# Logit sums in PSUM and fp8 source one-hots in a graph kernel

### Which function is being tuned?

```python
N_NODES = 3125                      # edge list: 103125 entries, loops included
for _ in range(2):                  # layer 0
    x = segment_sum(w[:, None] * x[c], r, N_NODES)
...
gate = silu(edge_attr @ W1.T + b1) @ W2.T + b2          # layer 1
adapt_logit = sum(emb[z[src]] * (emb[z[dst]] @ adaptW.T), axis=-1, keepdims=True)
gate = gate + adapt_logit
msg = gate * h[dst] * (cw * mj)[:, None]
agg = segment_sum(msg, src, N) / clip(segment_sum(mj, src, N), 1e-8)
x = layernorm(h + agg) * gamma + beta
```

### What does the change do?

Five things. The logit sum and its scaled form are written to PSUM, in the unused end of the octet's first gather bank, in place of the SBUF tile `adcw`. ScalarE copies the source one-hots from `hot` (bf16, lane-major) to fp8, slot-major, into one buffer beside the transposed ones. One store a batch takes both to HBM, 1.5 KB per partition and group where there were two of 1 KB. The message stage loads that in one piece of 192 KB per group in place of 256 KB, and its scatter takes the fp8 one-hots as they lie. VectorE waits for ScalarE's copy, and no longer for a store, before it overwrites `hot`; ScalarE waits for the common store. `adj_s` moves into another region.

```diff
+HOTW = 3 * GROUP * LANES // 2
...
-        hot_s = ones_w.bitcast(BF16)[:, :, 0:GROUP * LANES].rearrange("p u (l s) -> p u l s", s=GROUP)
+        hot_s = ones_w.bitcast(F8)[:, :, 0:GROUP * LANES].rearrange("p u (s l) -> p u s l", s=GROUP)
...
+        def adcw_ps(m):
+
+            at = 512 * (4 + m % 2 * 2) + GROUP * GW + 4
+            return banks[:, at:at + 4 * GROUP].rearrange("p (i s) -> p i s", i=2)
...
-            def store_hot(it, k):
-
-                n, of = groups_of(it, k)
-                hold(S["hot_made"], n + of)
-                sp.dma_start(ones_dram[...][:, :, 0:GROUP * LANES], hot[...]).then_inc(hot_stored[k], 16)
-
-            def store_turned(it, k):
+            def store_made(it, k):
 
                 n, of = groups_of(it, k)
                 hold(S["adj_copied"], batch_of(it, k) + 1)
                 sp.dma_start(adj_dram[...], adj_s[:, k, 0:of * PAIR_G, :]).then_inc(adj_stored[k], 16)
                 hold(S["turn_copied"], n + of)
-                sp.dma_start(ones_dram[...][:, :, GROUP * LANES:], turned_pair[:, k, 0:of, :]).then_inc(turned_stored[k], 16)
+                hold(S["hot_copied"], batch_of(it, k) + 1)
+                sp.dma_start(ones_dram[:, bass.ds(n * HOTW, of * HOTW)].rearrange("p (u c) -> p u c", u=of),
+                             wide_pair[:, k, 0:of, :]).then_inc(wide_stored[k], 16)
...
             def shadow(it, k):
 
                 n, of = groups_of(it, k)
+                act.wait_ge(S["hot_made"], n + of)
+                wait(act, wide_stored[k], 16 * (it - LAG))
+                act.nop(nofuse=True)
+                nc.scalar.activation(wide_s[:, k, 0:of, 0:GROUP * LANES].rearrange("p u (s l) -> p u s l", s=GROUP),
+                                     hot[:, 2 * k:2 * k + of, 0, :, :].rearrange("p u l s -> p u s l"), ACT.Copy, saturate=False).then_inc(S["hot_copied"], 1)
                 act.wait_ge(S["adj_done"], n + of)
                 wait(act, adj_stored[k], 16 * (it - LAG))
                 nc.scalar.activation(adj_s[...], counts_ps[...], ACT.Copy).then_inc(S["adj_copied"], 1)
-                wait(act, turned_stored[k], 16 * (it - LAG))
                 for p in range(of):
                     act.wait_ge(S["turn_done"], n + p + 1)
                     act.nop(nofuse=True)
-                    nc.scalar.activation(turned_s[:, k, p, :], turned_ps(p), ACT.Copy, saturate=False).then_inc(S["turn_copied"], 1)
+                    nc.scalar.activation(wide_s[:, k, p, GROUP * LANES:], turned_ps(p), ACT.Copy, saturate=False).then_inc(S["turn_copied"], 1)
...
@@ scatter
-                            last = nc.tensor.matmul(couple_ps(q)[:, t % 2, :, :], hot_s[:, u, :, t], mine, ...)
+                            last = nc.tensor.matmul(couple_ps(q)[:, t % 2, :, :], hot_s[:, u, t, :], mine, ...)
...
@@ make_hots
-                wait(dve, hot_stored[k], 16 * (it - LAG))
+                wait(dve, S["hot_copied"], batch_of(it, k) - RING + 1)
...
@@ make_msg
-                V.tensor_reduce(adcw[:, v, 0, 0:of], prod[:, v, 0:of, :], AX.X, ALU.add).then_inc(S["added"], 1)
+                V.tensor_reduce(adcw_ps(m)[:, 0, 0:of], prod[:, v, 0:of, :], AX.X, ALU.add).then_inc(S["added"], 1)
...
-                V.tensor_tensor(adcw[:, v, 1, 0:of], adcw[:, v, 0, 0:of], recs[:, :, FEAT], ALU.mult).then_inc(S["adcw_made"], 1)
+                V.tensor_tensor(adcw_ps(m)[:, 1, 0:of], adcw_ps(m)[:, 0, 0:of], recs[:, :, FEAT], ALU.mult).then_inc(S["adcw_made"], 1)
...
                 V.tensor_tensor(gated_r[:, v, 0:of, 0:FEAT], recs[:, :, 0:FEAT],
-                                adcw[:, v, 1, 0:of].rearrange("p (s o) -> p s o", o=1).to_broadcast([LANES, of, FEAT]), ALU.add).then_inc(S["gated_made"], 1)
+                                adcw_ps(m)[:, 1, 0:of].rearrange("p (s o) -> p s o", o=1).to_broadcast([LANES, of, FEAT]), ALU.add).then_inc(S["gated_made"], 1)
```

More of the change, by code:

```diff
@@ L132, in build @@
         adj_dram = dram("adj_dram", (LANES, ALL * PAIR_G * LANES), BF16)
-        ones_dram = dram("ones_dram", (LANES, ALL * 2 * GROUP * LANES), BF16)
+        ones_dram = dram("ones_dram", (LANES, ALL * HOTW), BF16)
         emb_dram = dram("emb_dram", (TYPES, 2 * EMB))
@@ L173, in build @@
         adj_words = 2 * PAIR_G * LANES // 2
-        turned_words = 2 * 2 * GROUP * LANES // 4
-        edges_or_nodes = sb("edges_or_nodes", [LANES, 2 * turn_words + RING * (adj_words + turned_words)])
+        wide_words = 2 * HOTW // 2
+        edges_or_nodes = sb("edges_or_nodes", [LANES, 2 * turn_words + RING * wide_words])
         edge_f = edges_or_nodes[:, 0:4 * CHUNKS].rearrange("p (i t) -> p i t", i=4)
         kspan = edges_or_nodes[:, 0:2 * turn_words].rearrange("p (u q c) -> p u q c", u=2, c=KEYW)
[L178 to L181, removed]
+        hot_words = TURN_G * GROUP * LANES
+        assert hot_words + RING * adj_words <= 2 * NB * TW
+        adj_s = keys_or_work[:, hot_words:hot_words + RING * adj_words].bitcast(BF16).rearrange("p (k q l) -> p k q l", k=RING, l=LANES)
+        wide_s, wide_pair = [edges_or_nodes[:, 2 * turn_words:].bitcast(dt).rearrange("p (k u c) -> p k u c", k=RING, u=2) for dt in (F8, BF16)]
         h_sb = edges_or_nodes[0:L, 0:NB * FEAT].rearrange("p (b f) -> p b f", f=FEAT)
@@ L286, in build @@
         rec_s = carve(LANES, BUFS * GROUP * REC).rearrange("p (u s c) -> p u s c", u=BUFS, s=GROUP)
-        ones_w = carve(LANES, BUFS * GROUP * LANES).rearrange("p (u c) -> p u c", u=BUFS)
+        ones_w = carve(LANES, BUFS * HOTW // 2).rearrange("p (u c) -> p u c", u=BUFS)
         ones_pair = ones_w.bitcast(BF16)
-        hot_s = ones_w.bitcast(BF16)[:, :, 0:GROUP * LANES].rearrange("p u (l s) -> p u l s", s=GROUP)
-        hot_t = ones_w.bitcast(F8)[:, :, 2 * GROUP * LANES:].rearrange("p u (a s l) -> p u a s l", a=2, s=GROUP)
+        hot_s = ones_w.bitcast(F8)[:, :, 0:GROUP * LANES].rearrange("p u (s l) -> p u s l", s=GROUP)
+        hot_t = ones_w.bitcast(F8)[:, :, GROUP * LANES:].rearrange("p u (a s l) -> p u a s l", a=2, s=GROUP)
         part = carve(LANES, PARTS * 2 * GROUP * 3 * AW // 2, BF16).rearrange("p (u s j f) -> p u s j f", u=PARTS, s=2 * GROUP, j=3)
@@ L325, in build @@
             couple_done couple_read rest_made prod_made added over_summed acc_step step late_made late_done
-            ostep dstep root_arg root_done parts_made hot_made adj_done adj_copied turn_done turn_copied col_done many_made ends_in
+            ostep dstep root_arg root_done parts_made hot_made adj_done adj_copied hot_copied turn_done turn_copied col_done many_made ends_in
             ends_stored otab_made otab_stored over_blank over_in over_hot over_counts over_adj over_used
@@ L335, in build @@
         kspan_in = [sem(f"kspan_in{u}") for u in range(2)]
-        hot_stored = [sem(f"hot_stored{k}") for k in range(RING)]
         adj_stored = [sem(f"adj_stored{k}") for k in range(RING)]
-        turned_stored = [sem(f"turned_stored{k}") for k in range(RING)]
+        wide_stored = [sem(f"wide_stored{k}") for k in range(RING)]
         col_in = [sem(f"col_in{k}") for k in range(COLS)]
@@ L493, in load_keys @@
                 sp.dma_start(kspan[:, odd, 0:groups, :], by_group_of[:, bass.ds((it - LAG) * TURN_G, groups), FEAT + 1:GROUP * REC]).then_inc(kspan_in[odd], 16)
-            def store_hot(it, k):
-                n, of = groups_of(it, k)
-                hold(S["hot_made"], n + of)
-                sp.dma_start(ones_dram[:, bass.ds(n * 2 * GROUP * LANES, of * 2 * GROUP * LANES)].rearrange("p (u c) -> p u c", u=of)[:, :, 0:GROUP * LANES],
-                             hot[:, 2 * k:2 * k + of, 0, :, :].rearrange("p u l s -> p u (l s)")).then_inc(hot_stored[k], 16)
-            def store_turned(it, k):
+            def store_made(it, k):
                 n, of = groups_of(it, k)
@@ L508, in store_turned @@
                 hold(S["turn_copied"], n + of)
-                sp.dma_start(ones_dram[:, bass.ds(n * 2 * GROUP * LANES, of * 2 * GROUP * LANES)].rearrange("p (u c) -> p u c", u=of)[:, :, GROUP * LANES:],
-                             turned_pair[:, k, 0:of, :]).then_inc(turned_stored[k], 16)
+                hold(S["hot_copied"], batch_of(it, k) + 1)
+                sp.dma_start(ones_dram[:, bass.ds(n * HOTW, of * HOTW)].rearrange("p (u c) -> p u c", u=of),
+                             wide_pair[:, k, 0:of, :]).then_inc(wide_stored[k], 16)
             def feed(it, k, odd, times):
@@ L518, in feed @@
                     load_batch(k, it * (RING * BE) + k * BE)
[L519 to L522, removed]
+                of = shadowed(it, k, 5)
+                if of:
+                    store_made(*of)
             turns(sp, feed)
@@ L539, in _ @@
                 else:
[L540 to L543, removed]
+                    store_made(*shadowed(it, k, 5))
                 if m == 3:
@@ L572, in _ @@
             sp.wait_ge(S["col_done"], 2 * NB)
-            all_landed(sp, hot_stored)
-            all_landed(sp, turned_stored)
+            all_landed(sp, wide_stored)
```

(10 more changed lines are left out.)

### What did one profiled run look like?

How to read it: one execution, slowest core, us unless ns; L and a number is a source line. 1 busy time by engine, 2 the same in 40 slices (tenths; PEclk the granted TensorE clock), 3 DMA queues, 4 the chain that set the end, 5 groups by cost and what they waited for, 6 DMA issues and landing times. The chain is left out here.

```text
span 1916.8 us, 63914 instructions
## 1 busy us (share of the span) xinstructions
PE 1465.2 (76%) x21084; PEld 1204.5 (63%) x21084; DVE 1586.0 (83%) x6467; ACT 940.4 (49%) x2119; POOL 1181.3 (62%) x1191
## 2 busy tenths in 40 slices
PE   5877878788888888888887864768377777777770
PEld 4645666666666666666666653768366666666670
DVE  9788999989999999999999991230699999999996
ACT  0234666566566566565565652420155555555550
POOL 6377777777777777777777777100155555555550
PEclk9999888877777777778778776989699999999995
DMA  6697665566665665656666649946388888888860
GB/s 229 215 317 241 183 201 179 177 190 178 190 192 164 193 194 170 197 178 175 194 177 185 189 153 321 342 138 252 123 242 242 244 245 242 246 243 246 245 197 13
DMA packets 340944, 395.08 MB, mean 206 GB/s; under 512 B 48680, under 2 KB 286906, under 8 KB 340788
## 3 DMA queue, kind: packets, MB, share of 16 engines
q1 hardware_dynamic: 306468, 336.94, 57.9%
q10 hardware_dynamic: 7200, 33.95, 4.8%
q0 software_dynamic: 27120, 22.03, 3.9%
HBM read 230.09 MB, written 162.64 MB: 205 GB/s over the span
## 5 line engine op out<-in xcount | busy, mean ns | idle before, releaser
L659 POOL DMA_INDIRECT records<-rec_r,pos_r x810 | 844.9, 1043 | 286.1 <-issue 237.6
L737 ACT ACTIVATE edges_or_nodes<-banks 128x1024 fp8e4<-128x1024 bf16 x325 | 314.7, 1020 | 32.2 <-DMA ones_dram<-edges_or_nodes 20.1
L913 PEld LDWEIGHTS banks<-keys_or_work 128*128 128x128 bf16 x1300 | 137.3, 122 | 261.4 <-DVE keys_or_work L1287 251.9
L1287 DVE TENSOR_TENSOR keys_or_work<-iota_g,kcur 128x1024 bf16<-128x1024 bf16 x325 | 210.3, 688 | 110.1 <-DMA ones_dram<-keys_or_work 92.1
L913 PE MATMUL banks<-keys_or_work 128*128 128x128 bf16 x1300 | 181.3, 297 | 156.0 <-DVE keys_or_work L1287 155.8
L1002 PE MATMUL banks<-arena 125*128 125x81 bf16 x3900 | 260.2, 200 | 45.6 <-DVE meta_or_parts L1443 44.7
L1209 DVE SCALAR_TENSOR_TENSOR same<-brow_r,room_r,earlier 128x128 bf16<-128x128 f16 x810 | 276.0, 341 | 0.0
L674 POOL TENSOR_TENSOR room_or_got<-room_or_got 128x256 f32<-128x256 f32 (+1 forms) x163 | 118.4, 726 | 238.5 <-ACT room_or_got L788 238.5
L732 ACT ACTIVATE edges_or_nodes<-banks 128x512 bf16<-128x512 f32 (+1 forms) x163 | 96.5, 592 | 344.0 <-DMA adj_dram<-edges_or_nodes 286.3
L921 PE MATMUL banks<-ident,keys_or_work 128*128 128x128 bf16 x2600 | 238.7, 264 | 30.0 <-ACT edges_or_nodes L737 29.8
L1005 PE MATMUL banks<-arena 125*128 125x32 bf16 x3900 | 250.9, 178 | 0.0
(11 more groups left out here) (198 smaller groups left out, 2672.6 us busy)
## 6 DMA issues: line engine op xcount, KB each, us to landing
arena<-ones_dram SPq DMA_DIRECT2D x325, 256.0 KB, 3.1
ones_dram<-keys_or_work SPq DMA_DIRECT2D x162, 256.0 KB
ones_dram<-edges_or_nodes SPq DMA_DIRECT2D x162, 256.0 KB
records<-blank ACTq DMA_DIRECT2D x50, 663.0 KB, 8.8
arena<-records SPq DMA_DIRECT2D x325, 102.0 KB, 3.3
arena<-adj_dram SPq DMA_DIRECT2D x39, 832.0 KB, 7.7
brow_r<-bucket_dram SPq DMA_DIRECT2D x162, 160.0 KB
edges_or_nodes<-records SPq DMA_DIRECT2D x54, 465.0 KB
```

The costliest lines, as they stand in the source:

```text
L659: pool.indirect_dma_start(reach, bass.IndirectOffsetOnAxis(ap=pos_r[:, r, c:c + 1], axis=0), rec_r[:, r, c, :], None).then_inc(stored[r], 16)
L737: nc.scalar.activation(turned_s[:, k, p, :], turned_ps(p), ACT.Copy, saturate=False).then_inc(S["turn_copied"], 1)
L913: last = nc.tensor.matmul(counts_ps[:, PAIR_G * p + t // 2, :], hot[:, 2 * k + p, 1, :, t // 2 + t % 2 * 2], hot[:, 2 * k + p, 0, :, t // ...
L1287: V.tensor_tensor(hot[:, g, :, :, :], iota_g[:, :, :].rearrange("p (o l) s -> p o l s", o=1).to_broadcast([LANES, 2, LANES, GROUP]), keys. ...
```

### How long did it take before?

| what | value |
|---|---|
| time, median of 3 runs | 1918.8 us (1917.91 to 1925.22) |
| profiled execution: its time, its span | 1918.54 us, 1916.8 us |
| busy over the span | PE 76%, VectorE (DVE) 83%, ScalarE (ACT) 49%, GpSimd (POOL) 62% |
| sort loop, 600 to 1050 us | of 450 us: DVE busy 410.95, ACT 276.24, POOL 348.75; DMA share 0.62, 183 GB/s |
| tail, 1200 to 1250 us | of 50 us: PE busy 39.84, DVE 13.47, ACT 25.23; DMA share 1.01, 343 GB/s |
| message stage, 1350 to 1850 us | of 500 us: DVE busy 454.10, PE 376.53, ACT 242.25, POOL 259.68; DMA share 0.79, 236 GB/s |

### What did the forecast say?

The prediction took the message stage as bound by a loop over two octets plus VectorE's chain, and the sort loop by GpSimd. 1918.8 - 40 (messages) - 7 (tail) gave about 1,872 us, range 1,835 to 1,902.

### Faster or slower?

Run time went down by 2.8%.

The changed kernel took 1867.26 us (median of 4 runs, 1861.49 to 1868.66) against 1918.36 us for the kernel before (median of 4, 1914.34 to 1925.22): a ratio of 0.972 with a 95% interval of 0.969 to 0.976, so 51 us faster. The span of the profiled execution went from 1916.8 to 1866.9 us.

What follows compares the result with a forecast made beforehand.

Steps and rivals of the forecast that it cites:

- Its reason: Message stage: with logit sums in PSUM the gate addition takes 0.56 us instead of 1.15 us, saving 0.59 us.
- Half of the saving, as said: Message stage: the loop over two octets holds the addition once, so an octet gains 0.30 us; 163 octets, 48 us.
- 8 us taken off for the split falling beside the other two-input subtraction: Message stage: GpSimd's split falls partly beside VectorE's subtraction with two SBUF inputs; 8 us off 48 us leaves 40 us.
- 7 us in the tail: Tail, where DMA is full: 18 batches store 128 KB less each, at about 340 GB/s, saving 7 us.
- The sort loop, counted at nothing: Sort loop: ScalarE's extra copy, about 1.02 us a step, costs nothing; GpSimd's five indirect stores fill the 6.7 us step.
- the danger named for the other side: Sort loop: larger store makes ScalarE late one step in three, 54 x 1.0 us; kernel about 1,950 us; slower 0.05.
- The smaller load: Message stage: a quarter less to load helps no path, since TensorE doesn't wait for loads there.

### Why was the prediction right?

The forecast was 1,872 us in a range of 1,835 to 1,902; 1867.26 us was measured. Its reason held, and two of its terms were mis-sized. (It gave VectorE as 95% busy while messages are made; between 1400 and 1800 us it was busy for 368.61 of 400 us, 92%. Nothing hung on that.)

**Main cause.** VectorE's addition that makes the gate of a message had both inputs in SBUF and ran while GpSimd's last split, which reads SBUF too, was running; it took 1.15 us where it takes 0.56 us without that neighbour. With the logit sums in PSUM it takes 0.56 us beside the same split, and the message stage, from its first addition to its last, went from 492.1 to 443.7 us: 48.4 of the 49.9 us by which the profiled execution became shorter. This is shown from three sides. With only the logits put back in SBUF the changed kernel took 1.0018 times the time before (1.0002 to 1.0033). With only the logits moved to PSUM the kernel before took 0.9747 (0.9719 to 0.9776), against 0.9724 for the whole change. And with the logits in SBUF but GpSimd's split cut to an eighth, the addition took 0.56 us; that kernel took 1873.38 us against 1924.27 us for the kernel before, a time in which TensorE no longer waited for the split either. The forecast took the 0.56 us from the first octet of the trace before, where no split ran beside it.

The Trainium skill, page "SBUF — State Buffer", section "SBUF: two separate sides", says that VectorE and GpSimd share a pair of SBUF ports under an exclusive lock, which a VectorE operation with two SBUF inputs contends for only against a GpSimd operation that reads SBUF, and that whoever starts first keeps it for its whole length. The traces agree: in the changed kernel with the logits put back in SBUF the split began at 1601.15 and ended at 1602.10, the addition beside it began at 1601.36 and ended at 1602.51, 0.41 us after the split; and where, in the changed kernel, a subtraction of VectorE with two SBUF inputs began 0.03 us ahead of the split, VectorE's took its usual 0.56 us and the split 1.29 us.

**Half of the saving, as said.** The forecast had an octet gain half of the 0.59 us, as a gather waits for the message two octets before and the addition lies once in that loop. Before, VectorE's own work was as tight: addition, message, ScalarE's first copy, subtraction and multiplication followed one another with no more than 0.04 us between, and on that way alone an octet would have gained the whole 0.59 us. Measured: the addition became 0.59 us shorter and the octet 0.30 us, from 3.04 to 2.74 us; VectorE's idle time before the logit sum rose from 0.13 to 0.50 us, nearly all of it a wait for GpSimd's product. With the product cut to a quarter, 0.41 us shorter, the changed kernel's octet fell by another 0.22 us. In the trace after, a gather begins 0.06 us behind the end of the message that it waits for. So the loop fits in size and in the trace. That it alone holds the octet is not shown: the scatter ahead of that gather, which waits for GpSimd's split, ends only 0.01 us before the gather begins, where before the change 0.47 us lay between, and cutting the product short shortened the split too. The forecast did not name this second way.

**First size that was off: 8 us taken off for the split falling beside the other two-input subtraction.** It does fall there, but mostly GpSimd paid: the subtraction's mean rose only from 567 to 581 ns, 2 us in all, while the split's rose from 953 to 1097 ns. The message stage gave 48.4 us, not 40.

**Second: 7 us in the tail, from 128 KB less to store in each of 18 batches at 340 GB/s.** The tail and the first pass took 141.4 us against 139.6 us before; with the sort loop and the second pass, everything ahead of the message stage moved by 0.8 us. In the experiments the same stretch took 141.9 and 143.1 us in two kernels with the separate stores and 144.9 and 142.9 us in two with the smaller common one, so the bytes bought nothing there either. The chain of waits of the changed kernel in the tail, 1195 to 1260 us, by line, suggests why:

```profile
by line: DMA ones_dram<-edges_or_nodes 50.2%; ACT edges_or_nodes L735 13.3%; PE banks L919 13.2%; PE banks L951 11.5%; PE banks L953 5.7%; SPq L504 3.5%; PE banks L911 2.9%; SPq L530 1.6%; issue 1.5%; SPq L498 0.6%; SPq L112 0.4%
```

Half of it is the landing of the common store (first entry), some 3 to 5.5 us each time, and then ScalarE's copies and TensorE's transposes and products of the next batch, in series, while the DMA share between 1240 and 1260 us was 0.72 (1.01 before). The transfers no longer fill the tail, but each batch now waits for its buffer's store before ScalarE's first copy. That this wait is the cause is read from the trace; no run isolates it. The two errors, 8 us too little and 7 us too much, nearly cancelled: that the forecast came within 5 us is in part luck.

**The sort loop, counted at nothing.** ScalarE's new copy took 1.12 us a step. VectorE waited for ScalarE 12.2 us in 104 steps where it had hardly waited (0.3 us), so the danger named for the other side, a ScalarE that is late because of the larger store, was there in small. GpSimd's five indirect stores a step, 1.04 us each with 0.30 us after each, still filled the step, and it waited for ScalarE 4.3 us in those steps, so nothing reached the end: VectorE left the sort loop at 1138.9 us against 1141.0 us.

**The smaller load.** It was said to help no path. With the logits in SBUF and the load a quarter smaller the message stage took 493.3 us against 492.1 us before. Right.

### What carries over to other kernels?

An operation of VectorE whose duration depends on what GpSimd does at that moment shows no wait in a profile; it shows as one form with two durations, here 0.56 and 1.15 us. Look for an occurrence without the neighbour (a first or last iteration) and take that as the price, then ask whether one of its inputs, here 8 numbers a partition, can live in PSUM. Before the saving is multiplied by the count, find the loop that the buffers close: with two sets of buffers an operation in the chain counted half here, 0.30 of 0.59 us an octet.

### What was not expected of the hardware?

The collision costs whoever comes second. Where GpSimd's split had begun first, VectorE's addition of 384 elements went from 0.56 to 1.15 us; where VectorE's subtraction of 392 elements, with two SBUF inputs, had begun first, GpSimd's split of 392 elements took 1.29 us, against 0.91 us where (with the product cut short) only its first 0.14 us fell beside that subtraction. In six octets of the changed kernel between 1400 and 1760 us the split began 0.19 to 0.26 us ahead of that subtraction instead, and there the subtraction took 1.06 to 1.13 us and the split 0.90 or 0.91 us. So a small shift in start times decides which. A small operation pays as well: VectorE's multiplication of 8 elements took 0.24 us with both inputs in SBUF, where (with GpSimd's split cut to an eighth) it began 0.21 us into the split, and 0.17 us in the changed kernel, where one of its inputs lies in PSUM. Within some 0.02 us the starts in the records don't tell who pays: in the kernel before, the same multiplication, with both inputs in SBUF, is recorded 0.01 us behind the start of a whole split and took 0.17 us.
